# Weight setup moved from a block of its own into the first router's steps, and the second router beside the first choice

**Trace summary.** How to read it: one execution, slowest core, us unless ns; L and a number is a source line. 1 busy time by engine, 2 the same in 40 slices (tenths; PEclk the granted TensorE clock), 3 DMA queues, 4 the chain that set the end, 5 groups by cost and what they waited for, 6 DMA issues and landing times.

```text
span 1487.6 us, 26396 instructions
## 1 busy us (share of the span) xinstructions
PE 1326.3 (89%) x8776; PEld 822.8 (55%) x8776; DVE 937.5 (63%) x3432; ACT 735.5 (49%) x1555; POOL 490.7 (33%) x1187
## 2 busy tenths in 40 slices
PE   1978799999999999999999899799999899777885
PEld 1447447655575566555765576455755467444442
DVE  5053366566676766765767765856667675677652
ACT  1323135455555564654655564555555554455553
POOL 1011033243434442343424432343333332345431
PEclk9979999999999999999999999999999999899987
DMA  6000100010111111110201111010101101011100
GB/s 205 7 0 11 75 23 24 27 55 34 41 48 63 39 45 41 41 61 33 69 34 44 42 45 41 34 46 26 55 33 43 45 25 62 25 62 63 60 22 8
DMA packets 45068, 65.41 MB, mean 44 GB/s; under 512 B 7123, under 2 KB 33030, under 8 KB 44934
## 3 DMA queue, kind: packets, MB, share of 16 engines
q1 hardware_dynamic: 38390, 57.42, 11.1%
q10 hardware_dynamic: 6544, 6.31, 1.4%
HBM read 47.20 MB, written 15.73 MB: 42 GB/s over the span
## 4 chain that ended last, share of the span: by engine, by line
PE 75%; DVE 14%; issue 3%; ACT 2%; DMA 2%; SPq 1%; POOL 0%; ACTq 0%; POOLq 0%; DVEq 0%
PE ps L1299 69%; DVE ps L1265 3%; PE ps L1381 2%; PE ps L1312 2%; DMA krep<-kparts 1%; DVE qmax L1263 1%; PE ps L1508 1%; DVE xn L1106 1%; DVE stats L1086 1%; ACT prob L1024 1%; DVE work L1167 1%; DVE x L1232 1%; DVE dispt L1229 1%; DVE mv L1089 1%; DVE dispt L1220 1%
## 5 line engine op out<-in xcount | busy, mean ns | idle before, releaser
L1265 DVE CUSTOM_DVE_ANT_0 ps<-ps,mask 128x512 f32<-128x512 f32 (+1 forms) x832 | 399.7, 506 | 272.3 <-PE ps L1299 269.5
L1024 ACT ACTIVATE prob<-ps 128x384 f32<-128x384 f32 (+1 forms) x768 | 397.7, 525 | 297.6 <-PE ps L1299 287.4
L903 POOL TENSOR_SCALAR_AFFINE_SELECT prob<-prob 128x128 f32<-128x128 f32 (+1 forms) x768 | 281.2, 370 | 692.4 <-ACT prob L1024 688.0
L1299 PE MATMUL ps<-krep,qrep 96*128 96x512 bf16 (+3 forms) x1024 | 273.5, 305 | 43.5 <-DVE qmax L1265 21.8
L1299 PE MATMUL ps<-qrep,krep 99*128 99x512 bf16 (+3 forms) x1024 | 269.7, 305 | 3.3 <-ACT prob L1024 3.0
L1299 PE MATMUL ps<-rh,rw_sb 128*128 128x512 f32 x600 | 255.1, 597 | 8.8 <-issue 7.6
L1299 PEld LDWEIGHTS ps<-krep,qrep 96*128 96x128 bf16 x1024 | 97.4, 99 | 210.8 <-issue 109.0
L1299 PE MATMUL ps<-prob,vaug 128*9 128x512 f32 (+3 forms) x2048 | 158.1, 452 | 0.0
L1299 PEld LDWEIGHTS ps<-qrep,krep 99*128 99x128 bf16 x1024 | 90.3, 99 | 70.6 <-issue 34.7
L944 ACT ACTIVATE rh<-ps,bias 128x512 f32<-128x512 f32 x120 | 82.5, 687 | 85.3 <-PE ps L1299 83.5
L1299 PEld LDWEIGHTS ps<-rh,rw_sb 128*128 128x128 f32 x600 | 88.4, 173 | 60.9 <-issue 42.9
(11 more groups left out here) (191 smaller groups left out, 1709.6 us busy)
## 6 DMA issues: line engine op xcount, KB each, us to landing
qrep<-qparts SPq DMA_DIRECT2D x192, 96.0 KB
krep<-kparts SPq DMA_DIRECT2D x192, 96.0 KB
qparts<-qparts SPq DMA_DIRECT2D x16, 384.0 KB, 2.5
kparts<-kparts SPq DMA_DIRECT2D x16, 384.0 KB, 2.5
ew_sb<-L_ffn_eW ACTq DMA_DIRECT2D x1, 2048.0 KB, 12.5
x<-L_attn_x SPq DMA_DIRECT2D x8, 256.0 KB, 5.3
out<-x SPq DMA_DIRECT2D x8, 256.0 KB, 2.3
rw_sb<-L_ffn_rW ACTq DMA_DIRECT2D x1, 1024.0 KB, 5.8
```

The costliest lines, as they stand in the source:

```text
L903: pool.affine_select(out=v, in_=v, compare_op=ALU.is_ge, fill=0.0, base=0, pattern=blocks_of + [[1, P]], channel_multiplier=-1).then_inc(c ...
L1024: act.activation(prob[:, k % PRING, PROB_AT[b]:PROB_TO[b]], bank(key_bank(k, b), 0, width(b)), ACT.Exp).then_inc(ex, 1)
L1265: ins = dve.tensor_tensor_reduce(out=v, in0=v, in1=mask[:, T - size:T], scale=1.0, scalar=LOWEST, op0=ALU.add, op1=ALU.max, accum_out=qmax ...
L1299: return pe.matmul(o, left, right, start=start, stop=stop, skip_group_check=True)
```

**Starting point.**

- median of 3 runs: 1491.47 us (1489.35 to 1494.76)
- the profiled execution: 1489.35 us
- its span: 1487.6 us
- TensorE (PE) busy: 1326.3 us, 89% of the span
- VectorE (DVE) busy: 937.5 us, 63%
- ScalarE (ACT) busy: 735.5 us, 49%
- chain that ended last: PE 75%, DVE 14%, issue 3%, ACT 2%, DMA 2%

**Reference program.**

```python
x = x + 0.5 * moe(layernorm(x))            # router: two hidden layers of 512, 8 experts, top 2, capacity 80
x = x + attention_0(layernorm(x))          # 16 heads of 8; low-rank weights dq, uq, dkv, uk, uv, wo0
x = x + 0.5 * moe(layernorm(x))
x = x + 0.5 * mix(layernorm(x))            # sigmoid(xr @ W_r.T) * (relu(xk @ W_k.T) ** 2 @ W_v.T)
x = x + attention_1(layernorm(x))          # chunked mask, biases bq, bk, bv, bo
x = x + 0.5 * mix(layernorm(x))

# moe, for one sequence
h = relu(x @ rW1 + rb1); h = relu(h @ rW2 + rb2)
scales = softmax(h @ rW3 + rb3); top_scales, experts = top_k(scales, 2)
# each expert takes its first 80 tokens: relu(t @ eW1 + eb1) @ eW2 + eb2, weighted by the scale
```

**Patch.** The setup block and its barrier go. Its work becomes steps of the plan: the loads of the first two x tiles are issued first, then the bias loads (semaphore b_in), then the small weights (w_in), then the other x tiles. TensorE's 17 setup steps ("setup", n) stand between the first router's steps, with four banks that the attention uses later (0 to 3). The constants but the identities are made after the first norms ("consts"), VectorE's fills of buffers come as one step ("pads"). The two routers of the first pair, interleaved before, follow one another: the second stands beside the first choice and the first dispatch, and the next pair's norm and first router layer beside the second choice.

```diff
-        prologue = (interleave(experts_norm(0, 0) + router(0, 0) + choice(0, 0), experts_norm(0, 1) + router(0, 1) + choice(0, 1))
-                    + interleave(dispatch(0, 0) + turned(0, 0), dispatch(0, 1)) + interleave(turned(0, 1), experts_norm(1, 0))
-                    + experts(0) + combine(0, 0) + interleave(prepare(0), router(1, 0)[:NC])
-                    + router(1, 0)[NC:] + combine(0, 1) + choice(1, 0) + [("rep", 0, i) for i in range(1, NH // UNIT)])
+        later, opening, second = router(1, 0), router(0, 0), router(0, 1)
+        prologue = ([("stats", 0, ("experts", 0), 0), ("apply", 0, ("experts", 0), 0), ("turn", 0, ("experts", 0)), ("setup", 0),
+                     ("stats", 1, ("experts", 0), 1), ("consts",), ("apply", 1, ("experts", 0), 1), ("pads",)]
+                    + opening[:NC + 5] + [("turn", 1, ("experts", 0))]
+                    + interleave(opening[NC + 5:], [("setup", n) for n in range(1, 10)])
+                    + interleave(choice(0, 0)[:-2], interleave(second[:12], [("setup", n) for n in range(10, STEPS)] + [("bo",)]))
+                    + interleave(choice(0, 0)[-2:] + dispatch(0, 0) + turned(0, 0), second[12:])
+                    + interleave(choice(0, 1) + dispatch(0, 1), experts_norm(1, 0) + later[:NC])
+                    + experts_turned(0) + combine(0, 0)
+                    + interleave(prepare(0), combine(0, 1) + later[NC:NC + 6]) + later[NC + 6:] + choice(1, 0)
+                    + [("rep", 0, i) for i in range(1, NH // UNIT)])
...
-                    for i in range(XS):
+                    fill(0)
+                    fill(1)
+                    with nc.allow_non_contiguous_dma(reason="small weights, once"):
+                        for dst, src in bias_loads:
+                            sp.dma_start(dst, src).then_inc(b_in, 16)
+                    with nc.allow_non_contiguous_dma(reason="small weights, once"):
+                        for dst, src in small_loads:
+                            sp.dma_start(dst, src).then_inc(w_in, 16)
+                    for i in range(PAIR, XS):
                         fill(i)
...
+                    with nc.allow_non_contiguous_dma(reason="weights, once"):
+                        act.dma_start(rw1_sb[:, :], rw1).then_inc(w_r1, 16)
+                        act.dma_start(rw2_sb[:, :, :], rw2.rearrange("(k p) n -> p k n", p=P)).then_inc(w_r2, 16)
+                        act.wait_ge(pads, 1)
+                        act.dma_start(rw3_sb[:, :, 0:E], rw3.rearrange("(k p) n -> p k n", p=P)).then_inc(w_r3, 16)
+                        act.dma_start(ew1_sb[:, :, :], ew1.rearrange("e c n -> c e n")).then_inc(w_ex, 16)
+                        act.dma_start(ew2_sb[:, :, :, :], ew2.rearrange("e (k p) n -> p e k n", p=P)).then_inc(w_ex, 16)
...
+                    def setup_step(n):
+                        left, right, need, (rows, width) = setup_steps[n]
+                        if n == 0:
+                            pe.wait_ge(b_in, 16 * len(bias_loads))
+                        if n == 1:
+                            pe.wait_ge(w_in, 16 * len(small_loads))
+                        if n >= SU_BANKS:
+                            pe.wait_ge(su_sb, n - SU_BANKS + 1)
+                        if need:
+                            pe.wait_ge(su_sb, need)
+                        if n == STEPS - 1:
+                            pe.wait_ge(su_bv, 1)
+                        o, k = bank(n % SU_BANKS, 0, width, 0, rows), left.shape[0]
+                        if right is None:
+                            pe.transpose(o, left, ident[0:k, 0:k]).then_inc(su_mm, 1)
+                        else:
+                            mm(o, left, right).then_inc(su_mm, 1)
+
+                    pe.wait_ge(consts, CONSTS_FIRST)
...
```

More of the change, by code:

```diff
@@ L213, in blocks @@
             return v.rearrange("p (t b i) -> p t b i", t=NT, i=BLOCK)
[L216 to L356, removed]
-                ]
-                shapes = [(QL, P)] + [(P, P)] * 8 + [(P, BIASES)] + [(P, P)] * 2 + [(QL, P), (P, P), (QL, P), (P, P), (P, P)]
-                @block.tensor
-                def _(pe):
-                    pe.wait_ge(w_in, 16 * SQUARES)
-                    pe.wait_ge(consts, CONSTS)
-                    for n, ((left, right, need), (rows, width)) in enumerate(zip(steps, shapes)):
-                        if n >= 6:
-                            pe.wait_ge(su_sb, n - 5)
-                        if left.shape[0] == BIASES:
-                            pe.wait_ge(b_in, 16 * (SMALL - SQUARES))
-                        if need:
-                            pe.wait_ge(su_sb, need)
-                        if n == len(steps) - 1:
-                            pe.wait_ge(su_bv, 1)
-                        o = bank(n % 6, 0, width, 0, rows)
-                        k = left.shape[0]
-                        if right is None:
-                            pe.transpose(o, left, ident[0:k, 0:k]).then_inc(su_mm, 1)
-                        else:
-                            pe.matmul(o, left, right, start=True, stop=True).then_inc(su_mm, 1)
-                @block.scalar
-                def _(act):
-                    act.wait_ge(pads, 1)
-                    for dst, src in loads[SMALL:]:
-                        with nc.allow_non_contiguous_dma(reason="weights, once"):
-                            act.dma_start(dst, src).then_inc(w_big, 16)
-                    act.wait_ge(w_in, 16 * SQUARES)
-                    targets = [
-                        (uq_t, False, 1.0), (wo0_t, False, 1.0),
-                        (aq[1][:, :], True, scale_sb[:, 0:1]), (ak[1][:, :], True, 1.0), (av[1][:, :], False, 1.0),
-                        (wo_t[:, :], False, 1.0), (wr_t[:, :], False, 1.0), (wk_t[:, :], False, 1.0),
-                        (wv_t[:, :], False, 1.0), (bias[:, :], False, 1.0), (aq[0][:, :], True, float(HD) ** -0.5), (m1_t, False, 1.0),
-                        (keff_t, False, 1.0), (ak[0][:, :], True, 1.0), (veff, False, 1.0), (av[0][:, :], False, 1.0)]
-                    for n, (o, ordered, by) in enumerate(targets):
-                        rows, width = shapes[n]
-                        act.wait_ge(su_mm, n + 1)
-                        i = bank(n % 6, 0, width, 0, rows)
-                        if ordered:
-                            i = i.rearrange(swap, f=2, d=HD)
-                            o = o.rearrange("c (f d h) -> c f d h", f=2, h=HALF)
-                        act.activation(o, i, ACT.Copy if isinstance(by, float) else ACT.Identity,
-                                       scale=by).then_inc(su_sb, 1)
-                    act.wait_ge(su_sb, BIAS_STEP)
-                    act.activation(bias[:, COL_BQ:COL_BQ + 1], bias[:, COL_BQ:COL_BQ + 1], ACT.Identity,
-                                   scale=scale_sb[:, 0:1])
-            nc.all_engine_barrier(sems_to_clear=range(setup_sems[0].num, setup_sems[-1].num + 1))
@@ new lines, in macaron @@
+        b_in = sem("b_in")
+        w_in = sem("w_in")
+        w_r1 = sem("w_r1")
+        w_r2 = sem("w_r2")
+        w_r3 = sem("w_r3")
+        w_ex = sem("w_ex")
+        pads = sem("pads")
+        consts = sem("consts")
+        su_mm = sem("su_mm")
+        su_sb = sem("su_sb")
+        su_bv = sem("su_bv")
+        square = {n: raw[:, 128 * i:128 * (i + 1)] for i, n in
+                  enumerate(("wo0", "wq", "wk", "wv", "wo", "w_r", "w_k", "w_v", "bias"))}
+        uq_in, uk_in, uv_in = (raw[:, 1152 + 64 * i:1216 + 64 * i] for i in range(3))
@@ new lines, in macaron @@
+        dq_in, dkv_in = (raw[0:QL, 1344 + 128 * i:1472 + 128 * i] for i in range(2))
+        uq_t = raw[0:QL, 1600:1728]
+        wo0_t = raw[:, 1728:1856]
+        m1_t = raw[:, 1856:1984]
+        keff_t = raw[0:QL, 1984:2112]
+        veff = raw[0:QL, 2112:2240]
+        bv_wide = raw[:, 2240:2368]
+        bo_wide = raw[:, 2368:2496]
+        bias_in = square["bias"]
+        bias_loads = [
+            (bias_in[COL_RB1:COL_RB1 + NC, :], rb1.rearrange("(c p) -> c p", p=P)),
+            (bias_in[COL_RB2:COL_RB2 + NC, :], rb2.rearrange("(c p) -> c p", p=P)),
+            (bias_in[COL_EB1:COL_EB1 + E * NC, :], eb1.rearrange("e (c p) -> (e c) p", p=P)),
+            (bias_in[COL_EB2:COL_EB2 + E, :], eb2),
+            *((bias_in[col:col + 1, f * P // 2:(f + 1) * P // 2].rearrange("a (d h) -> a d h", h=HALF),
+               b[f * P // 2:(f + 1) * P // 2].rearrange("(a h d) -> a d h", a=1, d=HD))
+              for col, b in ((COL_BQ, bq), (COL_BK, bk)) for f in range(2)),
+            (bias_in[COL_BV:COL_BV + 1, :], bv.rearrange("(a n) -> a n", a=1)),
+            (bias_in[COL_MR:COL_MR + 1, :], mu_r.rearrange("(a n) -> a n", a=1)),
+            (bias_in[COL_MK:COL_MK + 1, :], mu_k.rearrange("(a n) -> a n", a=1)),
+        ]
@@ new lines, in macaron @@
+        small_loads = [
+            (uq_in, uq), (dq_in, dq), (dkv_in, dkv), (uk_in, uk), (uv_in, uv), (square["wo0"], wo0),
```

(114 more changed lines are left out.)

7 lines of the change are left out of this document (6 added, 1 removed).

**Estimate beforehand.** The prediction took the kernel to be bound, where the change acts, by a serial start: small weights, setup block, barrier, then x. Its terms summed as -22 + 5 + 2.5 + 1 - 6.5 = -20 us, to 1471 us, range 1461 to 1481.

**Effect.** New time over old: 0.9826, so faster.

| | before | after |
|---|---|---|
| median | 1490.41 us (4 runs, 1489.3 to 1494.76) | 1466.01 us (4 runs, 1460.08 to 1470.58) |
| ratio | | 0.9826 (95%: 0.9801 to 0.985), 24.4 us less |
| the profiled execution | 1489.35 us | 1470.58 us |
| its span | 1487.6 us | 1468.9 us |

What follows compares the result with a forecast made beforehand.

Steps and rivals of the forecast that it cites:

- the start: Head of the kernel: router start moves from 40.3 to 18 us, 22 us gained.
- all the rest together: Behind the start: 5 us setup steps, 2.5 us unhidden evictions, 1 us attention-tile copies, against 6.5 us of removed waits.
- the landing of the bias loads: Before the bias transpose: eleven small loads behind x, last issued near 8 us, land at 18 us.
- the prediction's own lower case: Bias loads at the start: landing at 14 instead of 18 us; 14 or 23 moves the time 4 or 5 us.
- The setup steps: First router on TensorE: seventeen added setup steps share the engine, 5 us lost.
- 0.3 us a step: Setup steps on TensorE: cost per step, taken from three transposes in 1.49 us with their tail.
- The order: Prologue: 6.5 us of waits and low clock removed; 2.5 us lost to unhidden evictions, 1 us to less covered copies.
- the waits that the prediction wanted removed: Around the expert choices: waits for the chosen experts, 5.4 us, and for the weighted matrix, 4.0 us, go.
- The low clock behind the choice: Behind the chosen-experts wait: eight products in 5.75 us, where such groups need about 3.5; removed.
- The lone first router's gaps: First router without a partner: its two or three evictions are no longer hidden, about 2.5 us lost.
- The 1 us for copies into the attention tiles: Later prologue: less work to cover the copies into the attention tiles, 1 us lost.
- The way to a slower kernel: Attention loop: renumbered PSUM rooms double waits for VectorE's maxima (18.4, 17.9 us), about 1507 us; slower: 0.03.

**Why the prediction was right, and where its terms were off.**

The prediction said 1471 us, 20 us less, with a range of 1461 to 1481 us. Measured were 1466.01 us, 24.4 us less. Its mechanism held: an earlier start of the first router carries the gain, and the rest nearly cancels. It put the start at 22 us gained and all the rest together at 2 us lost. Up to the second copy of row maxima, a milestone right behind the prologue at 226.8 us before, the start brought 26.1 us and all the rest 0.1 us more.

**Main cause.** The first router's matrix products start at 14.20 us instead of 40.28 us, because they no longer stand behind all the small weights, the setup steps, the barrier and the fetch of x. Two runs isolate it. With this start alone, in the old order of all other steps, the kernel took 1474.6 us against 1489.3, 14.7 us less. With the changed kernel's router made to wait for all 27 small loads instead of the eleven bias loads, it started at 26.1 us and took 1477.2 us, which leaves 11.0 of the 24.4 us against the kernel before as measured beside it (11.2 us more than the changed kernel took in its own measurement). Asking for x first while the setup block stayed brought 1.3 us, with an interval that holds zero: it is the wait for the small weights and the steps behind it that cost the time, and the fetch of x only their end.

**The start: right in kind, sized too small.** The prediction put the landing of the bias loads at 18 us, and so the gain at 22 us, from a load issued equally late in the kernel before, which TensorE waited for until 19.0 us. The last bias load was issued at 7.5 us and its data were used at 13.9 us (12.8 us in a second execution); the gain was 26.1 us. This is the term that missed most, by 4 us; a landing of 14 us was the prediction's own lower case. The old figure was no landing time of that one load but the end of a wait for fourteen loads, thirteen of them weight matrices; the eleven loads of the biases are other data, and the old wait does not bound theirs. In the first 30 us of the changed kernel the large weights on ScalarE's queue took 58.0% of the 16 DMA engines' time and SyncE's queue 30.8%: both were served side by side, and the last bias load was in use 6.4 us after its issue, when 2.2 of the 5.5 MB of large weights were still to come. The Trainium skill, "DMA: Bandwidth & Descriptors", section "Issuing engines are not separate DMA queues", says that all transfers run on the same 16 DMA engines and interleave, whichever engine started them; these shares agree.

**The setup steps: 5 us said, about 4 to 5 us measured in the old order and 2.4 us net in the new.** In the old order, with the two routers interleaved, TensorE took 39.2 us from the first router product to the last logits of the pair without setup steps between (38.2 and 38.4 us in two other executions of the same order) and 43.1 us with them. In the new order it took 52.9 us without and 55.2 us with them. The difference between the two orders is not shown to be free room: in the new order without setup steps eight products took 5.38 us at a granted clock of 0.68, where eight others took 3.60 us, so some 1.8 us of it is clock. The eight transposes within the first router lengthened it by 0.7 us (24.5 against 23.7 us), and most of them stand between products with no gap, where each adds 0.11 us in either order (four products in 1.83 us instead of 1.72). The prediction's 0.3 us a step rests on a misread line: the 1.49 us are six transposes, not three.

**The order: 3 us net said (6.5 gained, 2.5 and 1 lost), 3.6 or 8.4 us measured.** Alone, with the setup block kept, the new order brought the second copy 3.6 us forward and the time down by 3.0 us (the interval reaches just past zero). On top of the early start it brought the copy 8.4 us forward and the time down by 9.0 us (1474.6 to 1465.6). The early start with the old order took 8.0 us more than the kernel before from the first product to the second copy: 3.9 us where the setup steps stand and 4.1 us behind them. Of the latter 3.2 us lie in two stretches whose work is the same and whose granted clock was 0.84 and 0.82 instead of 1.00. So the 4.9 us that the two parts bring together beyond their sum are, as far as the traces go, time at the lower clock that each part alone had and the changed kernel had not (3.2 and 1.8 us). One trace was taken of each part alone, so whether these low stretches come in every execution isn't shown.

Of the waits that the prediction wanted removed, that for the weighted matrix fell from 4.0 to 1.5 us. Of the 5.4 us for the chosen experts, 2.2 us belonged to the next pair's choice and stayed; the first pair's 3.1 us became 2.3 us. The low clock behind the choice did not go either but moved to the second dispatch, where eight products took 4.24 us; at full clock they take 2.32 us, and not the 3.5 us that the prediction compared with, which was a group half at the lower clock. The lone first router's gaps, charged with 2.5 us, are 0.82, 0.87 and 0.45 us, 2.1 us in all. The 1 us for copies into the attention tiles did not come: no wait for them stands ahead of the first scores. The terms behind the start thus came out near zero in sum without each being right.

**What did not reach the time.** The start brought 26.1 us, and what came behind it up to the second copy evened out (186.4 us against 186.5), so 26.2 us stood there (26.9 us in the second execution); the medians differ by 24.4 and 23.7 us. The attention loop behind it runs in the same time to 0.05 us over nineteen copies and then differs in single steps of 1 to 3 us where the granted TensorE clock is lower in one execution than in the other. The two steps looked at closest, at the 22nd and 32nd copy, show between two executions of the unchanged kernel too, with 1.06 and 2.92 us, so they are not the change's doing. A third, 1.7 us at the 33rd, came in both executions of the changed kernel and in none of the unchanged one, but 1.5 us came back at the 38th, and with the same loop behind a later start neither was there. Whether the 2 to 3 us between prologue and medians are more than such scatter stays open; single runs of one kernel lie up to 14 us apart.

**The way to a slower kernel** that the prediction named, other PSUM rooms doubling the loop's waits for VectorE's maxima, did not happen: 18.4 and 17.9 us before, 18.1 and 17.7 us after.

**What to carry to other kernels.**

A setup block costs all that stands in it, since the first real work starts behind its last load; split the loads by who needs them first, and let the first work wait for those alone (here eleven small loads of 27; waiting for all of them cost 10 us at the milestone and 11 to 13 us in the medians). Setup steps laid between the first work's own products are cheap against that: all 17 cost 2.4 to 5 us of TensorE here, and a lone transpose 0.11 us. When a line of a profile sums several waits or instructions (here 5.4 us in two waits, 1.49 us for six transposes), look up each before one is counted as removed. When two traces differ behind the place of a change, compare the granted clock of the same work before the difference is put down to the change. When a change moves only the head of a long program, measure it at a milestone right behind the head, as the tail's scatter can hide several microseconds.

**What the runs showed of the hardware.**

The granted clock drops in episodes that come or stay away from one execution of the same program to the next, at places where TensorE has been partly idle, and with nearly fixed prices. Ahead of the 22nd copy the price was 0.97, 0.97, 1.01 and 1.06 us in four executions of three kernels and none in four others; ahead of the 32nd it was 2.82, 2.83, 2.91 and 2.92 us in the same four, and 1.27 us in one more. Before the last copy it was 2.5 us (a granted clock of 0.73 against 1.00), in three executions of two kernels and in none of the other five. The same is seen in the prologue: a stretch of 24 matrix products with an idle time of 2.8 us in it ran at 1.00 in two executions of the unchanged kernel, in 8.8 us each, and at 0.84 in the one with the early start alone, in 10.4 us. Between most other copies two executions agree to 0.01 or 0.02 us. The Trainium skill, "TensorE: Matmul & The Clock Gate", section "What's actually happening", says that the monitor behind the clock runs freely and is not reset when a kernel starts. That would give such a scatter, and the second execution of the unchanged kernel agrees with it (0.50 where the first had 1.00); that this is the cause is not shown, as the traces don't hold the phase.
